# Cross attention's operands as half-precision pairs, its queries made transposed

**Profile.** How to read it: one execution, slowest core, us unless ns; L and a number is a source line. 1 busy time by engine, 2 the same in 40 slices (tenths; PEclk the granted TensorE clock), 3 DMA queues, 4 the chain that set the end, 5 groups by cost and what they waited for, 6 DMA issues and landing times. The chain is left out here.

```text
span 707.5 us, 14299 instructions
## 1 busy us (share of the span) xinstructions
PE 590.5 (83%) x4746; PEld 455.3 (64%) x4746; DVE 472.0 (67%) x907; ACT 408.8 (58%) x989; POOL 259.0 (37%) x291
## 2 busy tenths in 40 slices
PE   6627768999999999999999999999859778899980
PEld 4516547777777777777777777767646454566650
DVE  2994346677877877877867867866867686733332
ACT  2465146567667667667667667664536647643431
POOL 3421023354254254255245245243323721432332
PEclk9975687899999999999999999999975999999995
DMA  8916100210200200200200200220317586333324
GB/s 261 267 30 185 44 28 31 45 29 30 74 29 30 72 28 30 72 28 30 72 28 30 72 28 30 69 93 31 100 51 280 169 273 201 53 61 57 58 31 111
DMA packets 55329, 57.34 MB, mean 81 GB/s; under 512 B 17286, under 2 KB 44238, under 8 KB 55054
## 3 DMA queue, kind: packets, MB, share of 16 engines
q1 hardware_dynamic: 50910, 50.89, 23.7%
q0 software_dynamic: 4384, 5.99, 4.9%
HBM read 46.74 MB, written 10.13 MB: 80 GB/s over the span
## 5 line engine op out<-in xcount | busy, mean ns | idle before, releaser
L659 POOL TENSOR_TENSOR c_rcp<-c_sum,neg_one 112x2 f32<-112x2 f32 x64 | 44.6, 696 | 203.1 <-ACT probs L802 203.1
L663 POOL TENSOR_TENSOR probs<-probs,c_rcp 112x750 f32<-112x750 f32 x64 | 91.9, 1435 | 5.0
L802 ACT ACTIVATE probs<-ps_s,c_neg 112x375 f32<-112x375 f32 x128 | 72.7, 580 | 22.8 <-DVE c_neg L1042 21.6
L694 ACT ACTIVATE kt_hi<-ps_o 128x376 fp32r<-128x376 f32 x64 | 31.8, 497 | 67.6 <-PE ps_o L156 67.6
L1718 POOL DMA_INDIRECT moe_sum<-gsh_hi,xs_in x21 | 34.0, 1617 | 85.2 <-ACT gsh_hi L1766 70.3
L1046 DVE SCALAR_TENSOR_TENSOR cpt_lo<-ps_t,cpt_hi 125x672 f16<-125x672 f32 x64 | 54.3, 848 | 12.2 <-ACT cpt_hi L809 12.2
L1995 PE MATMUL ps_h<-w_ex,xst_hi 128*128 (+1 forms) x168 | 57.9, 387 | 2.8 <-DVE xst_lo L1805 2.7
L1042 DVE TENSOR_REDUCE c_neg<-ps_s 112x2 f32<-112x750 f32 x64 | 59.3, 927 | 1.2 <-PE ps_s L156 1.1
L154 PE MATMUL ps_o<-ctxt_hi,w_k_lo 128*128 128x376 f32 x128 | 49.4, 386 | 8.0 <-DVE oct_lo L930 6.9
L1410 PE MATMUL ps_t<-ident,probs 112*128 112x112 f32 x384 | 48.7, 264 | 4.6 <-DVE cpt_lo L1046 4.4
L1037 DVE SCALAR_TENSOR_TENSOR v_lo<-ps_vx,v_scale,v_hi 125x512 f16<-125x512 f32 x48 | 35.9, 747 | 24.6 <-ACT v_hi L794 24.1
(11 more groups left out here) (315 smaller groups left out, 1784.8 us busy)
## 6 DMA issues: line engine op xcount, KB each, us to landing
chunk<-in_L_ffn_ew_dram SPq DMA_DIRECT2D x24, 512.0 KB, 3.5
spare<-in_L_ffn_ew_dram SPq DMA_DIRECT2D x18, 512.0 KB, 6.1
store<-in_L_ffn_ew_dram SPq DMA_DIRECT2D x6, 512.0 KB, 5.1
ctx_raw<-in_ctx_dram SPq DMA_DIRECT2D x8, 375.0 KB
moe_in<-chunk SPq DMA_DIRECT2D x1, 2709.0 KB, 14.1
plain_raw<-in_L_xattn_w_kv_dram SPq DMA_DIRECT2D x2, 1024.0 KB, 15.9
xs_in<-moe_in SPq DMA_DIRECT2D x15, 129.0 KB, 2.0
ctx_all<-in_ctx_dram SPq DMA_DIRECT2D x1, 1800.0 KB, 22.1
```

Of the source, the lines that this page charges most:

```text
L659: pool.tensor_tensor(c_rcp[:, s % 2, :], c_sum[:, s % 2, :], neg_one[:, :], ALU.pow).then_inc(sg["c_rcp_ready"], 1)
L663: pool.tensor_tensor(p, p, r, ALU.mult).then_inc(sg["p_normed"], 1)
L802: act.activation(probs[:, s % 2, h, 0:SK], ps_s[0:N, h, 0:SK], ACT.Exp, bias=c_neg[:, s % 2, h:h + 1], accum_out=c_sum[:, s % 2, h:h + 1]) ...
```

**Timings so far.**

| what | value |
|---|---|
| time, median of 3 runs | 703.99 us (700.55 to 706.14) |
| the profiled execution's own time | 709.33 us |
| its span | 707.5 us |
| TensorE busy | 590.5 us (83%) |
| VectorE busy | 472.0 us (67%) |
| ScalarE busy | 408.8 us (58%) |
| GpSimd busy | 259.0 us (37%) |
| mean granted clock of TensorE | 0.921 of full speed |
| the preparation ends, about | 52 us |
| the loop over entries, about | 100 to 530 us |

**Task.**

```python
x = _layernorm(x + _L0_attn_ref(x, qkv_w, qkv_b, proj_w, proj_b))
x = _layernorm(x + _L0_xattn_ref(x, ctx, ln_gamma, ln_beta, w_q, w_kv, w_out, b_out, gate))
x = _layernorm(x + _L0_ffn_ref(x, gate_w, ew1, ew2, ew3, sw1, sw2, sw3))
# inside the cross attention: 16 heads of 64
xn = _layernorm(x, ln_gamma, ln_beta)
q = (xn @ w_q).reshape(B, SQ, 16, 64)
k, v = split(context @ w_kv)
attn = softmax(einsum('bqhd,bkhd->bhqk', q * 64 ** -0.5, k))
out = einsum('bhqk,bkhd->bqhd', attn, v).reshape(B, SQ, 1024)
out = (out @ w_out + b_out) * tanh(gate)
```

**Change tried.** The weights of keys, values, queries and output, the contexts, the normed activations and the cross attention's outputs become pairs of float16 where they were pairs of fp32r. So that float16 holds them, each is scaled by a power of two that is found on the chip: the preparation takes magnitudes of the four weights, finds the powers by two small transposes, and only then splits the weights; later scales undo them. The query product has weights and activations exchanged, so that queries come out transposed, and the row fills, the copies and the transposes go. Contexts are padded so that each piece of 125 rows can be loaded as 128 columns. Before the loop one value piece (`V10`) less is made; the loop's first entry makes it.

```diff
@@ -64,6 +64,9 @@
 CHUNKS = 3 * (EXP + 1)
 LATE = CHUNKS - 3 * (B - 1)
 P_SCALE = 2.0 ** 14
+V_SHIFT = 2.0 ** -14
+CW = SK + P - SKT
+WO, WKEY, WVAL, WQ, XN = range(5)
 CP = 120
 CROWS = B * SK // CP
 CG = 5
...
     "T0": ("pt_lo", 4, 0), "T1": ("pt_lo", 4, 1), "T2": ("pt_lo", 4, 2), "T3": ("pt_lo", 4, 3),
     "O0": ("o_summed", 2, 0), "O1": ("o_summed", 2, 1), "OT": ("ot_lo", 1, 0),
     "PJ": ("res1", 1, 0),
-    "NT": ("xnt_hi_ready", 2, 1), "R0": ("q_rows", 2, 0), "R1": ("q_rows", 2, 1), "Q0": ("qt_lo", 2, 0), "Q1": ("qt_lo", 2, 1),
+    "NT": ("xnt_hi_ready", 2, 1), "Q0": ("qt_lo", 2, 0), "Q1": ("qt_lo", 2, 1),
 }
 V_FILLS = ["V00", "V01", "V02", "V10", "V11", "V12"]
...
@@ -93,14 +96,14 @@
 FILL_AT = {(0, 2): ["QA"], (0, 3): ["QB"], (0, 4): ["KA"], (1, 0): ["KB"], (1, 3): ["S0", "S1"],
            (2, 1): ["S2", "S3"], (2, 3): ["T0"], (2, 4): ["T1"], (3, 1): ["O0", "T2"],
            (3, 2): ["T3"], (3, 4): ["O1"], (5, 1): ["OT", "C0"], (5, 3): ["C1", "PJ"],
-           (6, 3): ["NT"], (7, 1): ["R0", "R1"], (7, 2): ["Q0", "Q1"]}
+           (6, 3): ["NT"], (7, 1): ["Q0", "Q1"]}
 V_AT = {0: "V02", 2: "V10", 3: "V11", 4: "V12", 6: "V00", 7: "V01"}
 def v_here(b, s, more):
-    return s in V_AT and (s < 6 or more) and (later(b) or s not in (0, 2))
+    return s in V_AT and (s < 6 or more) and (later(b) or s != 0)
...
@@ -288,20 +298,32 @@
                     act.wait_ge(sg["v_sum"], i)
                 act.activation(v_abs[:, :, :], v_all[:, 4 * i:4 * i + 4, :], ACT.Abs, accum_out=v_sum[:, i:i + 1]).then_inc(sg["v_sum"], 1)
+            def plain_magnitude(i):
+                (w, _), _ = plain[i]
+                act.wait_ge(sg[f"plain{i}"], 16)
+                act.activation(w[:, :, :].rearrange("p k n -> p (k n)").bitcast(BF16), plain_raw[i][:, :], ACT.Abs,
+                               accum_out=m_all[:, i:i + 1]).then_inc(sg["w_sum"], 1)
             def plain_hi(i):
                 (w, _), _ = plain[i]
-                act.wait_ge(sg[f"plain{i}"], 16)
-                hi(w[:, :, :].rearrange("p k n -> p (k n)"), plain_raw[i][:, :]).then_inc(sg["plain_hi"], 1)
+                act.wait_ge(sg["w_scaled"], 1)
+                act.wait_ge(sg["w_sum"], 3)
+                act.activation(w[:, :, :].rearrange("p k n -> p (k n)"), plain_raw[i][:, :], ACT.Copy,
+                               scale=w_s[:, i:i + 1]).then_inc(sg["plain_hi"], 1)
             for b0 in range(B // 2):
                 for i in range(2):
                     xt_hi(2 * b0 + i, i)
-                if b0 >= 1:
-                    plain_hi(b0 - 1)
+                if b0 == 1:
+                    plain_magnitude(WO)
+                    plain_magnitude(WKEY)
+                if b0 == 2:
+                    plain_magnitude(WQ)
                 if b0 == 3:
                     v_magnitude(0)
-            plain_hi(3)
+            for i in range(4):
+                plain_hi(i)
             for k in range(KD):
                 act.wait_ge(sg["w_full"], 5 + k)
                 hi(w_proj[0][:, k, :], ps_w[:, k, 256:512]).then_inc(sg["w_hi"], 1)
...
@@ -354,10 +376,45 @@
             def plain_lo(i, half):
                 dst, src, part = plain_parts(i, half)
                 dve.wait_ge(sg["plain_hi"], i + 1)
-                dve.tensor_tensor(dst, src, part, ALU.subtract).then_inc(sg["plain_lo"], 1)
+                dve.scalar_tensor_tensor(dst, src, w_s[:, i:i + 1], part, op0=ALU.mult, op1=ALU.subtract)\
+                    .then_inc(sg["plain_lo"], 1)
...
+            def norm_bound():
+                dve.wait_ge(sg["consts2"], 5 * 16)
+                for i, name in enumerate(("gamma", "beta")):
+                    dve.tensor_reduce(m_ln[:, i:i + 1], consts[name][:, :], X, ALU.max, apply_absolute_value=True)\
+                        .then_inc(sg["ln_max"], 1)
+                dve.wait_ge(sg["ln_max"], 2)
+                dve.scalar_tensor_tensor(m_all[:, XN:XN + 1], m_ln[:, 0:1], float(D) ** 0.5, m_ln[:, 1:2], op0=ALU.mult, op1=ALU.add)\
+                    .then_inc(sg["w_max"], 1)
+            def weight_powers():
+                dve.wait_ge(sg["w_col_full"], 1)
+                dve.reduce_max(m_low[:, :], ps_w[0:5, 0, 0:P], X).then_inc(sg["w_low"], 1)
+                dve.wait_ge(sg["w_low"], 1)
+                dve.tensor_scalar(m_low[:, :], m_low[:, :], 2.0 ** -50, None, ALU.max).then_inc(sg["w_low"], 1)
+                dve.wait_ge(sg["w_low"], 2)
+                dve.tensor_tensor(m_low[:, :].bitcast(I32), m_low[:, :].bitcast(I32), inf[0:5, 0:1].bitcast(I32), ALU.bitwise_and)\
+                    .then_inc(sg["w_low"], 1)
+            def weight_scales():
+                dve.wait_ge(sg["w_col_full"], 2)
+                dve.tensor_copy(w_p[:, :], ps_w[:, 1, 0:5]).then_inc(sg["w_pow"], 1)
+                dve.wait_ge(sg["w_pow"], 1)
+                dve.tensor_tensor(w_s[:, :].bitcast(I32), w_p[:, :].bitcast(I32), inf[:, :].bitcast(I32), ALU.bitwise_xor)\
+                    .then_inc(sg["w_pow"], 1)
+                dve.scalar_tensor_tensor(consts["qs"][:, :], w_p[:, WQ:WQ + 1], CROSS_SCALE * 2.0 ** -26, w_p[:, XN:XN + 1],
+                                         op0=ALU.mult, op1=ALU.mult).then_inc(sg["q_consts"], 1)
+                dve.wait_ge(sg["w_pow"], 2)
+                dve.tensor_scalar(w_s[:, :], w_s[:, :], 2.0 ** 12, None, ALU.mult).then_inc(sg["w_scaled"], 1)
+                dve.wait_ge(sg["w_scaled"], 1)
+                for name in ("gamma", "beta"):
+                    dve.tensor_scalar(consts[name][:, :], consts[name][:, :], w_s[:, XN:XN + 1], None, ALU.mult)\
+                        .then_inc(sg["ln_scaled"], 1)
             xt_lo(0, 0)
             xt_lo(1, 1)
+            norm_bound()
             dve.wait_ge(sg["consts"], 32)
             for b0 in range(B // 2):
...
+            for i in (2, 3):
+                for half in range(2):
+                    plain_lo(i, half)
             for k in range(KD):
                 dve.wait_ge(sg["w_hi"], 5 + k)
                 lo(w_proj[1][:, k, :], ps_w[:, k, 256:512], w_proj[0][:, k, :]).then_inc(sg["wt_lo"], 1)
             dve.wait_ge(sg["v_sum"], 2)
-            dve.reduce_max(v_cols[0:N, 2:3], v_sum[:, :], X).then_inc(sg["v_cols"], 1)
+            dve.wait_ge(sg["zeroed"], 2)
+            dve.reduce_max(v_cols[0:N, 1:2], v_sum[:, :], X).then_inc(sg["v_cols"], 1)
             dve.wait_ge(sg["ctx_sum"], CG)
             dve.reduce_max(v_cols[0:CP, 0:1], ctx_sum[:, :], X).then_inc(sg["v_cols"], 1)
             dve.wait_ge(sg["gate_ready"], 1)
             dve.tensor_scalar(consts["b_out"][:, :], consts["b_out"][:, :], consts["gate"][:, 0:1], None, ALU.mult)\
                 .then_inc(sg["bias_out_gated"], 1)
+            dve.scalar_tensor_tensor(consts["gate_w"][:, :], consts["gate"][:, 0:1], 2.0 ** -25, w_p[0:N, WVAL:WVAL + 1],
+                                     op0=ALU.mult, op1=ALU.mult).then_inc(sg["gate_w"], 1)
+            dve.wait_ge(sg["gate_w"], 1)
+            dve.tensor_tensor(consts["gate_w"][:, :], consts["gate_w"][:, :], w_p[0:N, WO:WO + 1], ALU.mult).then_inc(sg["gate_w"], 1)
         @block.tensor
...
@@ -435,8 +501,16 @@
                         x_transpose(2 * b0 + 2 + i, i)
                 for i in range(2):
                     project(2 * b0 + i, i)
+                    if b0 == 2 and i == 1:
+                        pe.wait_ge(sg["w_sum"], 3)
+                        pe.wait_ge(sg["w_max"], 2)
+                        pe.transpose(ps_w[0:5, 0, 0:P], m_all[:, :], ident[:, :]).then_inc(sg["w_col_full"], 1)
+                    if b0 == 3 and i == 0:
+                        pe.wait_ge(sg["w_low"], 3)
+                        pe.transpose(ps_w[:, 1, 0:5], m_low[:, :].to_broadcast([5, P]), ident[0:5, 0:5]).then_inc(sg["w_col_full"], 1)
             pe.wait_ge(sg["raw1"], 16)
+            pe.wait_ge(sg["w_pow"], 1)
...
@@ -497,16 +571,18 @@
         mv = sb("mv", [N, 2, 2])
         rstd = sb("rstd", [N, 2])
         xnt_f = sb("xnt_f", [P, KD, N])
-        xnt = pair("xnt", [P, KD, N])
+        xnt = half_pair(nc, ctx, "xnt", [P, KD, N])
         ctx_raw = sb("ctx_raw", [SKT, ST, D])
-        ctxt = pair("ctxt", [P, KD, SKP])
+        ctxt = half_pair(nc, ctx, "ctxt", [P, KD, CW])
         qt = pair("qt", [P, PAIRS, N])
         kt = pair("kt", [P, 2, SKP])
         v = half_pair(nc, ctx, "v", [SKT, 2, ST, 512])
-        v_row = sb("v_row", [3, 1])
+        v_row = sb("v_row", [2, 1])
         v_mask = sb("v_mask", [P, 4])
-        v_pow = sb("v_pow", [P, 3])
+        v_pow = sb("v_pow", [P, 2])
+        kc = sb("kc", [P, 1])
+        q_scale = sb("q_scale", [P, 1])
         v_scale = sb("v_scale", [P, 2])
         o_scale = sb("o_scale", [P, 1])
         gate_v = sb("gate_v", [N, 1])
...
@@ -697,12 +772,12 @@
                 if later(b):
                     act.wait_ge(sg["a_full"], fill_no("O1", b - 1))
                 else:
-                    act.wait_ge(sg["v_scaling"], 9)
+                    act.wait_ge(sg["v_scaling"], 6)
```

(110 more changed lines are left out.)

49 lines of the change are left out of this document (23 added, 26 removed).

**After the run.** Faster: a run takes 2.6% less time than it did.

The kernel after the change takes 685.50 us (median, 684.11 to 685.91); before it was 704.03 us in the same comparison. The ratio is 0.9736, 95% interval 0.9698 to 0.9773: 18.5 us or 2.6% faster.

A forecast was written before the change was run, and what follows sets the result against it. TensorE, the fullest engine, was taken as the bound: 2.2 us saved an entry, 80% landing, so 1.8 us times 7.5, 13 us; preparation costs 3 us, the first batch gives 3 us back; 690 us, range 680 to 701.

The forecast's parts named there:

- TensorE's stream sets an entry's length: Attention loop: TensorE is fullest, 60.87 of 65 us busy, so its loss per entry counts seven or eight times.
- The queries: Query product in each entry: 3.6 us of matmuls and transposes become 48 matmuls at 0.055 us, 2.6 us; 1.0 us saved.
- The pace of keys, values and output: Key, value and output matmuls in each entry: half precision takes 0.01 to 0.015 us off each, 1.2 us an entry.
- VectorE gets nothing back: VectorE in each entry: its splits keep their sizes, so no time is saved there; it is busy 79%.
- The preparation: Before the loop: three more magnitude passes on ScalarE and later splits of four weights cost 3 us, without a row.
- Ahead of the loop: First batch: one value product, the row copies and the transposes go from ahead of the loop, 3 us back.
- The strongest way to the other side: Query matmuls: 128-column weight loads not hidden, starts every 0.10 us, 4.8 us an entry instead of 3.6; kernel 708 us.

**Why the prediction came out right, and where its terms were off.**

The forecast was 690 us with a range of 680 to 701; 685.5 us was measured. The direction, the place and the range held. Four terms missed: two gave more than forecast, one cost more, and one that had been put at nothing gave something. That the total came within 5 us is in part because these partly cancel.

**The main cause.** The kernel is 18.5 us faster mainly because the query product gives the queries transposed: with that alone put back to rows, copies and transposes, all operands still in half precision, the kernel took 698.55 us, 13.1 us more than the 685.5 us of the full change. The faster pace of keys, values and output comes second: with these alone back in fp32r the kernel took 696.68 us, 11.2 us more, of which about 7 us are seen in the entries' lengths and the rest stands beside a lower clock. The order ahead of the loop, with the value piece moved into the first entry, gave about 2.5 us (688.03 us with both put back). Against that stand the scales found on the chip: with fixed ones the kernel took 678.63 us, 6.9 us less, of which 2.3 us is a pass that the kernel before had too. With 4.6 us for the scales and 7 to 8 us for the pace, 13.1 + 7.5 + 2.5 - 4.6 = 18.5 us, which is the change measured; with the full 11.2 us for the pace it is 22.2 us. So close a sum is in part luck, as each term is uncertain by a microsecond or more, and it leaves out the cheaper split of the values (below), which stayed in all four kernels.

**TensorE's stream sets an entry's length.** Right. An entry fell from 53.4 to 50.8 us, while TensorE stayed busy for 92% of the stretch from 225 to 290 us.

**The queries: 1.0 us of TensorE work saved an entry, of which 80% lands.** Mis-sized, and it is the step with the largest error. The last step of an entry, which holds the query product, fell by 1.67 us, twice what was forecast with the discount. The 48 matmuls took 2.37 us where 2.6 had been taken, as they start every 0.049 us and not every 0.055. The 0.05 us that the forecast started from it called the floor of the weight load; no run shows that it is one. And the forecast priced only instructions. The old form also made the scores wait 0.48 us for the splits of the queries, because these stood behind the copies and transposes; that wait was in the trace of the kernel before and was left out of the sum. With the old form put back it was there again, 0.69 us. Landing at 80% was the wrong picture here: removing a chain gave back its work and its wait.

**The pace of keys, values and output: 1.2 us an entry, 80% lands.** Right in size: with these alone back in fp32r an undisturbed entry took 51.8 us and not 50.8, 1.0 us for the 0.96 forecast. But it lands by place and not by share. The step with the output product gave 0.45 us of it, three steps in the middle of the entry nothing.

**VectorE gets nothing back, as its splits keep their sizes.** Wrong in part. The split of a value piece fell from 747 to 687 ns on VectorE and its rounding from 693 to 602 ns on ScalarE, as their scale became a constant of the program. The step of an entry in which the keys had waited 0.18 us for VectorE behind such a split became 0.27 us shorter, and it stayed so (7.60 us) with keys, values and output back in fp32r. Splits that newly took a scale from a tile grew: one of the queries from 619 to 680 ns. No run puts this back alone.

**The preparation: 3 us.** Too small, about 4.6 us. Fixed scales gave 6.9 us, less the 2.3 us of a pass that the kernel before had too. In the traces the loop's block began at 56.95 us where it had begun at 51.92, 5.0 us later, though with the same preparation it also began at 54.34 us. The forecast counted magnitude passes on ScalarE, which had room; what cost was that the splits of the weights on VectorE, 2.5 us each, cannot start before the scales are known, so three of the four now run at the very end, where two did.

**Ahead of the loop: 3 us back.** Too small. From the block's first operation to the first scores it took 49.9 us before and 41.6 us after, 8.3 us less. How this divides is not shown: with the queries as rows and transposes it took 45.1 us, with keys, values and output in fp32r 45.2 us, with the old order and value piece 45.3 us, and these three differences of 3.5 to 3.6 us sum to more than 8.3. The clock differed as well (0.59 from 50 to 100 us before, 0.66 after, 0.54 with fp32r), and the unchanged stretch took 43.2 us in the run with fixed scales.

**The strongest way to the other side: weight loads that are not hidden, a start every 0.10 us, 708 us.** It did not happen. A load of 128 half-precision columns took 98 ns by the record, but starts were 0.049 us apart, which is about 112 columns at 2.4 GHz (0.047 us).

The two traces differ by more than the medians, 24.2 us up to the last scores: 8.3 - 5.0 = 3.3 us ahead of the loop, 6.0 in the first entry (54.4 to 48.4), 14.2 in the next six, of which one was at a low clock after the change, and 0.7 in the last. The profiled execution of the kernel before, at 709.33 us, was itself 5.3 us above its median, and its first entry had a stretch at a low clock (0.50 from 120 to 125 us).

**What to carry to other kernels.**

When a product's result has to be turned, see whether the product itself can give it turned, with weights and activations exchanged; it then also loads full 128-column weights and streams only the 112 real tokens. Price a removed chain by its work plus the wait that it put on whoever stood at its end, which the timeline shows as idle time with a releaser. A scale found on the chip costs what it delays, not what it computes: look at what has to stand behind it, and on which engine.

**What the runs showed of the hardware that was not expected.**

The granted clock falls for a few us at a time, inside a loop that is otherwise the same from entry to entry within 0.3 us. In the kernel after, one third step took 12.03 us and not 10.36. The windows view of TensorE there (busy, granted clock, DMA share, GB/s):

```profile
405.00:410.00 5.00, 4.91 (x58) 1.00 0.07 27
410.00:415.00 5.00, 3.98 (x41) 0.98 0.00 0
415.00:420.00 5.00, 4.88 (x31) 0.68 0.00 0
420.00:425.00 5.00, 4.97 (x57) 1.00 0.36 105
```

At 415 to 420 us the clock was 0.68, between stretches at 0.98 and 1.00. The same in the first entry of the kernel before, where the fourth step took 11.31 us and not 7.87:

```profile
110.00:115.00 5.00, 4.47 (x32) 0.87 0.02 3
115.00:120.00 5.00, 3.18 (x33) 0.81 0.09 11
120.00:125.00 5.00, 5.00 (x31) 0.50 0.25 93
125.00:130.00 5.00, 4.95 (x38) 0.66 0.01 3
```

After the first entry, in the six traces, such a step came not at all in the kernel before, once in the kernel after (seventh entry), once with the queries made as rows (seventh), twice with fp32r keys, values and output (second and fifth), once with the old order (fifth), and not at all with fixed scales; each time it was the third step, and each cost 1.5 to 1.7 us. What sets it off was not tried. It is why two traces alone can't price a change of 2 us.

In half precision, a 512-column matmul started every 0.216 us, in fp32r every 0.23 us; 256 columns every 0.11 us against 0.12. So fp32r costs about 7% at these widths, and its weight loads take twice as long by the record (189 against 98 ns) without showing in the starts by more than that.

A scale that is a constant of the program was cheaper than one read from a column of a tile: 602 against 693 ns for the rounding of a value piece on ScalarE, and 687 against 747 ns for its split on VectorE, at the same shape and types. The roundings that went the other way, from no scale in a tile to one, rose from 496 to 581 ns (contexts) and from 541 to 636 ns (queries) on ScalarE; for the contexts the type written changed as well, for the queries it did not.
